# Scale rows ahead of a code transfer, and dequantization steps of 1024 columns in a new order on ScalarE and VectorE

### What does this kernel compute?

```python
x = x + ffn0(cond0(x))      # acts on the 128 tokens of each core
x = x + ffn1(lora_ffn(x))   # second layer
# cond0: x @ weight[id].T, weight 512x512, chosen by an index
# ffn0:  Wg, Wu (1792x512) and Wd (512x1792) are stored as int32 codes 0..15
w  = NF4_CODE[q] * absmax[block of 64]
h  = silu(x @ Wg.T) * (x @ Wu.T)
y  = h @ Wd.T
# lora_ffn: SwiGLU, inner size 1376, each projection with a rank-16 term by index
# ffn1: rows quantized to -127..127, SwiGLU of inner size 256, quantized again, down
```

### Which lines change?

`WHOLE` becomes empty, so groups 2 to 4 are split into two pieces of one unit each: there are 22 pieces where there were 19, and pieces are renumbered (piece p is half p % 2 of group p // 2). 154 steps take the place of 133: 78 on ScalarE and 76 on VectorE, where it was 67 and 66. The loads of `spread_f` and `scale_rows` go ahead of that of `code(2)`, which is the third half megabyte of codes. The two lists of steps are in a new order. The arithmetic of each column stays.

```diff
--- before.py
+++ after.py
@@ -65,7 +65,7 @@
 CODE_C = -32538662.0
 CODE_UNIT = 4.422100455264086e-08
 READ_LAST = I32
-WHOLE = range(2, 5)
+WHOLE = ()
 PIECES = tuple((g, h) for g in range(GROUPS) for h in ((None,) if g in WHOLE else (0, 1)))
 
 QUADS = -(-FT // 4)
@@ -279,10 +279,10 @@
 
             sp.dma_start(ring.bitcast(I32)[:, 0:HEAD + half(0)], first).then_inc(half_in[0], 16)
             sp.dma_start(code(1, I32), nf_q[0][:, half(0):2 * half(0)]).then_inc(half_in[1], 16)
-            sp.dma_start(code(2, I32), nf_q[1]).then_inc(half_in[2], 16)
             sp.dma_start(spread_f[:], spread).then_inc(spread_in, 16)
             sp.dma_start(scale_rows[:].rearrange("r (u n) -> r u n", u=SPREAD_UNITS), sc_rows.rearrange("u r n -> r u n")
                          ).then_inc(scale_rows_in, 16)
+            sp.dma_start(code(2, I32), nf_q[1]).then_inc(half_in[2], 16)
             sp.dma_start(code(3, I32), nf_q[2]).then_inc(half_in[3], 16)
             load_q(2)
             load_q(3)
@@ -373,79 +373,90 @@
             step(0, 0)
             step(0, 1)
             step(0, 2)
-            step(1, 1)
-            step(1, 2)
-            step(1, 3)
+            step(0, 3)
+            step(0, 4)
+            step(0, 5)
             step(1, 4)
-            step(2, 1)
-            step(2, 2)
+            step(1, 5)
+            step(1, 6)
             step(3, 0)
-            step(3, 1)
-            step(3, 2)
+            step(2, 4)
+            step(2, 5)
+            step(2, 6)
             step(4, 0)
-            step(4, 1)
-            step(4, 2)
+            step(3, 5)
+            step(5, 0)
             step(4, 3)
             step(4, 4)
-            step(4, 5)
+            step(5, 2)
             step(4, 6)
-            step(5, 5)
             step(6, 1)
+            step(5, 4)
+            step(7, 0)
+            step(6, 4)
+            step(5, 6)
+            step(6, 6)
+            step(7, 3)
+            step(8, 0)
+            step(9, 0)
+            step(7, 5)
             copy_y()
-            step(7, 0)
-            step(8, 0)
-            step(6, 3)
+            step(9, 2)
+            step(10, 0)
+            step(8, 4)
             silu_h(0)
-            step(6, 4)
-            step(7, 3)
-            step(8, 3)
+            step(8, 5)
+            step(10, 2)
+            step(9, 5)
+            step(10, 3)
+            step(11, 1)
             silu_h(1)
-            step(7, 5)
-            step(8, 4)
-            step(7, 6)
-            step(8, 5)
+            step(11, 2)
+            step(10, 5)
+            step(13, 0)
+            step(12, 0)
             silu_h(2)
-            step(8, 6)
-            step(10, 0)
-            step(9, 1)
-            step(11, 0)
+            step(13, 1)
+            step(12, 1)
+            step(11, 6)
+            step(13, 3)
             silu_h(3)
-            step(9, 3)
-            step(10, 3)
-            step(12, 0)
-            step(10, 4)
+            step(12, 3)
+            step(14, 1)
+            step(15, 0)
+            step(13, 6)
             silu_h(4)
-            step(11, 3)
-            step(13, 0)
-            step(10, 5)
-            step(13, 1)
-            step(12, 3)
+            step(14, 3)
+            step(15, 1)
+            step(14, 4)
+            step(16, 0)
             silu_h(5)
-            step(12, 4)
-            step(11, 6)
-            step(12, 5)
-            step(13, 4)
-            step(14, 0)
+            step(16, 1)
+            step(14, 6)
+            step(16, 3)
+            step(15, 5)
             silu_h(6)
-            step(13, 6)
-            step(14, 1)
-            silu_h(7)
-            step(14, 2)
-            step(16, 0)
-            step(15, 2)
-            step(14, 4)
-            step(15, 4)
-            step(16, 3)
-            step(15, 6)
             step(17, 0)
             step(16, 5)
             step(17, 1)
-            step(18, 0)
-            step(17, 3)
+            silu_h(7)
+            step(17, 2)
+            step(18, 1)
+            step(19, 0)
             step(17, 4)
-            step(17, 5)
-            step(17, 6)
+            step(19, 1)
+            step(18, 4)
+            step(20, 1)
+            step(19, 3)
             step(18, 6)
+            step(20, 2)
+            step(19, 5)
+            step(21, 1)
+            step(20, 4)
+            step(21, 3)
+            step(20, 5)
+            step(21, 5)
+            step(21, 6)
 
             act_.wait_ge(pe_t, 1)
             act_.activation(t_sb[:], ps[0:R_ROWS, T_BANK, 0:S], ACT.Copy, scale=0.5).then_inc(t_done, 1)
@@ -535,101 +546,111 @@
 
             indices()
             step(1, 0)
-            step(0, 3)
-            step(0, 4)
-            step(0, 5)
+            step(1, 1)
+            step(1, 2)
+            step(1, 3)
+            step(2, 0)
             step(0, 6)
-            step(2, 0)
+            step(2, 1)
+            step(2, 2)
+            step(2, 3)
             weights(0)
-            step(1, 5)
-            step(1, 6)
             weights(1)
-            step(2, 3)
-            step(2, 4)
-            step(2, 5)
-            step(2, 6)
-            weights(2)
+            step(3, 1)
+            step(3, 2)
             step(3, 3)
             step(3, 4)
-            step(3, 5)
+            weights(2)
+            step(4, 1)
+            step(4, 2)
             step(3, 6)
+            step(5, 1)
             weights(3)
-            step(5, 0)
-            step(5, 1)
-            step(5, 2)
+            step(4, 5)
+            step(6, 0)
             step(5, 3)
-            step(5, 4)
-            step(6, 0)
             weights(4)
+            step(6, 2)
+            step(6, 3)
+            step(5, 5)
+            step(7, 1)
+            step(6, 5)
+            step(7, 2)
             weights(5)
-            step(5, 6)
-            step(6, 2)
             weights(6)
+            step(7, 4)
+            step(8, 1)
+            step(9, 1)
+            step(8, 2)
+            step(7, 6)
+            step(8, 3)
             weights(7)
-            step(7, 1)
-            step(8, 1)
+            step(9, 3)
+            step(10, 1)
             h_mul(0)
-            step(7, 2)
-            step(8, 2)
-            step(6, 5)
-            step(7, 4)
-            step(6, 6)
+            step(9, 4)
+            step(8, 6)
+            step(11, 0)
+            weights(8)
+            step(9, 6)
+            step(10, 4)
+            weights(9)
             h_mul(1)
-            weights(8)
-            weights(9)
+            step(11, 3)
+            step(10, 6)
+            step(11, 4)
             weights(10)
             h_mul(2)
-            step(9, 0)
+            step(11, 5)
+            step(13, 2)
+            step(14, 0)
+            step(12, 2)
             weights(11)
-            step(10, 1)
-            step(9, 2)
-            step(10, 2)
             h_mul(3)
-            step(11, 1)
-            step(9, 4)
-            step(11, 2)
-            step(9, 5)
-            step(12, 1)
-            step(9, 6)
+            step(13, 4)
+            step(12, 4)
+            step(13, 5)
+            step(12, 5)
+            step(14, 2)
+            step(12, 6)
             h_mul(4)
             weights(12)
-            step(12, 2)
-            step(11, 4)
-            step(10, 6)
-            step(11, 5)
-            step(13, 2)
             weights(13)
+            step(15, 2)
+            step(14, 5)
+            step(15, 3)
             h_mul(5)
-            step(13, 3)
+            step(16, 2)
+            step(15, 4)
             weights(14)
-            step(12, 6)
-            step(13, 5)
+            step(16, 4)
+            step(15, 6)
+            h_mul(6)
             weights(15)
-            h_mul(6)
-            step(15, 0)
+            step(16, 6)
+            step(18, 0)
+            h_mul(7)
             weights(16)
-            h_mul(7)
-            step(15, 1)
-            step(14, 3)
-            step(16, 1)
+            step(17, 3)
+            step(18, 2)
+            step(20, 0)
             add_x(0)
-            step(15, 3)
-            step(16, 2)
-            step(14, 5)
-            step(15, 5)
-            step(14, 6)
-            step(16, 4)
+            step(18, 3)
+            step(17, 5)
+            step(19, 2)
+            step(17, 6)
+            step(18, 5)
             weights(17)
+            step(19, 4)
+            step(21, 0)
             weights(18)
-            step(16, 6)
-            step(17, 2)
+            step(20, 3)
+            step(19, 6)
+            step(21, 2)
             weights(19)
-            step(18, 1)
-            step(18, 2)
             add_x(1)
-            step(18, 3)
-            step(18, 4)
-            step(18, 5)
+            step(21, 4)
+            step(20, 6)
             weights(20)
             weights(21)
             add_x(2)
```

### Where does the old version spend its time?

The page is one execution under the profiler, slowest core; times in us unless marked ns, Lnnn a source line. Parts: engine busy times, 40 slices in busy tenths (PEclk is TensorE's granted clock), DMA queues, the critical chain, the costliest instruction groups (busy, mean ns, idle before and its releaser), DMA issues.

```text
span 134.6 us, 1782 instructions; the slowest of 8 cores (132.4 to 134.6 us)
## 1 busy us (share of the span) xinstructions
PE 108.2 (80%) x720; PEld 93.9 (70%) x720; DVE 90.6 (67%) x143; ACT 81.8 (61%) x91; POOL 13.9 (10%) x16
## 2 busy tenths in 40 slices
PE   0009800297999999959999999999999999997981
PEld 0005100297999999949999999999999734366971
DVE  0356999999999999999999995000000592289352
ACT  3698899999999999999999982000001300034200
POOL 0002100001840000000000000019900000000000
PEclk9999999999999888888888888888888888888887
DMA  3999999999999999999999999930000000000002
GB/s 94 255 284 335 320 307 302 331 348 312 271 302 283 317 377 292 367 349 347 328 305 329 330 291 330 319 138 0 0 0 5 0 0 0 0 0 0 0 0 78
DMA packets 7367, 27.75 MB, mean 206 GB/s; under 512 B 624, under 2 KB 1088, under 8 KB 6848
## 3 DMA queue, kind: packets, MB, share of 16 engines
q1 hardware_dynamic: 6976, 25.76, 59.6%
q0 software_dynamic: 384, 1.89, 4.6%
HBM read 27.39 MB, written 0.26 MB: 205 GB/s over the span
## 4 chain that ended last, share of the span: by engine, by line
PE 53%; DVE 19%; DMA 17%; ACT 6%; issue 2%; SPq 1%; DVEq 0%; POOLq 0%
PE ps L758 18%; PE ps L733 11%; DMA cond_f<-in_cond_w,index 10%; PE ps L820 9%; DVE ring L492 9%; DMA ring<-in_nf_q 7%; DVE ring L511 5%; PE ps L750 5%; ACT ring L359 4%; PE ps L718 3%; PE ps L862 2%; PE ps L775 2%; PE ps L812 1%; DVE quant L664 1%; PE ps L762 1%
## 5 line engine op out<-in xcount | busy, mean ns | idle before, releaser
L359 ACT ACTIVATE ring<-ring 128x1024 int32<-128x1024 int32 (+8 forms) x67 | 73.3, 1155 | 4.5 <-DMA ring<-in_first 2.0
L492 DVE TENSOR_SCALAR ring<-ring 128x1024 int32<-128x1024 int32 (+7 forms) x66 | 47.1, 745 | 2.7 <-DMA ring<-in_nf_q 1.7
L718 PE MATMUL ps<-yt,ring 128*128 128x128 f32 x224 | 28.9, 298 | 2.3 <-DVE ring L511 1.6
L718 PEld LDWEIGHTS ps<-yt,ring 128*128 128x128 f32 x224 | 28.4, 212 | 2.8 <-DVE ring L511 1.9
L758 PE MATMUL ps<-x1t,w1g 128*128 128x128 f32 x88 | 19.6, 310 | 0.0
L758 PE MATMUL ps<-x1t,w1u 128*128 128x128 f32 x88 | 19.4, 308 | 0.0
L758 PEld LDWEIGHTS ps<-x1t,w1g 128*128 128x128 f32 x88 | 15.7, 223 | 0.2
L758 PEld LDWEIGHTS ps<-x1t,w1u 128*128 128x128 f32 x88 | 15.7, 223 | 0.0
L733 PE MATMUL ps<-ht,ring 128*128 128x128 f32 x112 | 15.5, 308 | 0.1
L733 PEld LDWEIGHTS ps<-ht,ring 128*128 128x128 f32 x112 | 15.2, 223 | 0.3 <-issue 0.3
L750 PE MATMUL ps<-xt,cond_f 128*128 128x128 f32 x32 | 6.7, 404 | 9.8 <-DMA cond_f<-in_cond_w,index 9.8
(11 more groups left out here) (62 smaller groups left out, 69.7 us busy)
## 6 DMA issues: line engine op xcount, KB each, us to landing
ring<-in_nf_q SPq DMA_DIRECT2D x9, 1024.0 KB, 19.0
w1g<-in_w_g SPq DMA_DIRECT2D x4, 704.0 KB, 25.7
w1u<-in_w_u SPq DMA_DIRECT2D x4, 704.0 KB, 24.7
w1d<-in_w_d SPq DMA_DIRECT2D x2, 1280.0 KB, 25.7
scale_dn<-in_sc_dn SPq DMA_DIRECT2D x1, 1792.0 KB, 19.5
consts<-in_rows SPq DMA_DIRECT2D x1, 1152.0 KB, 16.2
ring<-in_nf_q SPq DMA_DIRECT2D x2, 512.0 KB, 7.5
wqg<-in_wq_gu SPq DMA_DIRECT2D x1, 1024.0 KB, 17.3
```

The source lines that it names most:

```text
L359: act_.activation(code(p, written), code(p, read), ACT.Copy, scale=a, bias=b).then_inc(step_done[p], 1)
L492: dve.tensor_scalar(code(p, written), code(p, read), a, b, ALU.mult, ALU.add).then_inc(step_done[p], 1)
L718: mm = pe.matmul(ps[:, GU_BANKS[j], (slot + g) * P:(slot + g + 1) * P], w[:, (2 * k + g) * P:(2 * k + g + 1) * P], yt[:, k, :], start=(k = ...
```

### What were the times without the change?

| What | Value |
|---|---|
| Time, median of 3 runs | 135.39 us (135.04 to 135.44) |
| Profiled execution, own time | 136.44 us |
| Its span, slowest core (core 0) | 134.6 us (all cores 132.4 to 134.6) |
| PE, DVE, ACT busy | 108.2, 90.6, 81.8 us |
| DMA moved | 27.75 MB |

### Did it help?

New time over old: 1.0083, so slower.

| What | Before | Changed |
|---|---|---|
| Median | 135.33 us (134.64 to 136.45, 20 runs) | 136.68 us (135.6 to 138.78, 20 runs) |
| Ratio of undisturbed runs | | 1.0083, 95% interval 1.0056 to 1.0111 |
| Profiled execution, span of its slowest core | 136.44 us, 134.6 us (core 0) | 136.67 us, 134.8 us (core 1) |
| Cores of that execution | 132.4 to 134.6 us | 132.1 to 134.8 us |

The changed kernel is slower by 0.8%, about 1.1 us. The two profiled executions don't show it: that of before was 1.1 us above its own median, that of the changed kernel lay on it. TensorE's granted clock over the span is either 0.96 to 1.0 or 0.84 to 0.92 on a core, and a core of the first kind ends some 8 us sooner, so cores are compared only with cores of the same kind ("full clock" and "low clock").

The account below looks back on a forecast made before the run. Dequantization was taken to bound the kernel until about 61 us, through the weights of units 12 and 13. Unit 13's gain of 0.7 us decided: 135.4 - 0.7 = 134.7 us, range 133.4 to 136.0.

Parts of the forecast that it names:

- The early scale rows take away most of VectorE's wait: At 8.8 us on VectorE: loading the scale rows earlier was to remove most of a 2.50 us wait.
- Piece 2 then lands a little later, and VectorE soon waits for that: After the early scale rows: the third half megabyte of codes lands a little later and VectorE waits; no separate size given.
- both engines together are about 1.5 unit steps ahead by 18 us: Start of the dequantization: ScalarE and VectorE together gain about 1.5 unit steps by 18 us, 0.6 to 0.7 us.
- The split itself costs about nothing: Whole-group steps split in two: 1.91 us against 2 x 0.975 on ScalarE, 1.23 against 2 x 0.62 on VectorE.
- Unit 13 decides: Weights near 61 us: unit 12 comes some 2 us sooner, unit 13 only about 0.7 us, which sets the gain.
- later weights stay ahead of TensorE: Behind unit 13, to 120 us: condition that TensorE, running almost without a gap, needn't wait for weights; no size given.
- The copy of y stands behind 21 unit steps: After the landing at 11.7 us: a stalled step could make TensorE wait; one microsecond gives 136.4 us; slower had 0.24.

### Why was the prediction wrong?

The prediction was 134.7 us, 0.7 us less than before, with 0.24 for slower; measured were 136.68 us, a ratio of 1.0083 (1.0056 to 1.0111).

**The main cause.** The scale rows, put ahead of piece 2 (the third half megabyte of codes), made piece 2 land about 0.95 us later, and the new lists of steps hand that lateness on to the end, on each core apart. In the new lists VectorE has only four steps of 512 columns ahead of piece 2, and ScalarE's next steps depend on VectorE's. Over the 40 cores of five profiled executions with the new lists and the rows first, TensorE's start of unit 14 (the first of the down product) rises by 1.01 us for each microsecond that piece 2 lands later. On the mean core piece 2 landed at 8.69 us and unit 14 began at 63.32 us there; in the two executions of the new lists with the codes first it was 7.75 and 62.55 us. A smaller cause, 0.5 us per core, is the late weights of unit 18: with one step of VectorE's list moved behind them the low cores took 132.96 us in place of 133.48. With both taken back, the loads and that step, the ratio to the kernel before was 0.9996 (0.9960 to 1.0031); with that step alone moved it was 1.0132 (1.0052 to 1.0212), on another chip. Measured against the kernel before on the same chip, the mean low core was 1.19 us behind with the changed kernel, 0.67 us behind with the step alone moved, and 0.31 us ahead with both taken back.

**"The early scale rows take away most of VectorE's wait": the wait went, but not by them.** The 2.50 us ahead of the first weights were gone in the changed kernel. They were nearly gone with the rows loaded late again, too (none on six of eight cores, 0.29 and 0.58 us on two). The new list has 6.5 unit steps ahead of the first weights where the old one has 3.5 (a unit step is 1024 columns; a step of 512 counts half, a whole one twice), and these steps fill the time. So within the new lists the early rows had next to nothing left to win.

**"Piece 2 then lands a little later, and VectorE soon waits for that", and "both engines together are about 1.5 unit steps ahead by 18 us", 0.6 to 0.7 us: this step failed.** The wait for piece 2 was foreseen but put at too little: it ate up what the order of the steps had won. In profiled executions unit 14 began at 62.55 us on the mean core with the new lists and the codes first, against 63.14 us with the old lists and the codes first (two executions each, on four chips): about 0.6 us won, near the size forecast. With the rows first as well it began at 63.32 us, and 0.8 us of it were lost again. Piece 2 is issued at 2.60 us in place of 1.65, as each of the two small loads holds SyncE's queue for 0.4 to 0.5 us, whatever its bytes (4 and 56 KB). VectorE stood 1.85 us for it on the mean core of one execution of the changed kernel. In one execution with the copy of y issued two steps earlier, piece 2 landed at 7.2 us on one core and at 11.4 us on another; both were at full clock, reached unit 14 4.44 us apart and ended 4.4 us apart. With the old lists the same new order of the loads cost the mean core 0.04 us (124.70 against 124.66 us): there VectorE really waited for the rows, and one wait took the other's place. Even so it spread the cores, with a standard deviation of 0.88 us in place of 0.60, and as the slowest core sets the time, the ratio was 1.0043 (1.0010 to 1.0076). The new lists spread too: 1.00 us over the 160 low cores of the changed kernel, 0.75 us over 96 with both causes taken back. On descriptor order the Trainium skill ("DMA: Bandwidth & Descriptors", section "Queues, rings and completion order") says that each DMA engine takes descriptors in ring order. No run here shows the order itself; the traces show that piece 2 took 5.8 to 6.3 us from issue to landing on the mean core of four executions with the small loads behind it, and 5.9 to 6.6 us in six with them ahead, so it came later by their issue and hardly by their 60 KB.

**"The split itself costs about nothing": held.** With the split alone, cores at the full clock took 124.60 us against 124.59, the others 132.51 against 132.29.

**"Unit 13 decides", its weights "only about 0.7 us" sooner: too small a part of the list.** In the profiled executions of the first measurement they ended at 60.33 us on the mean of eight cores, before at 60.64: 0.3 us sooner, in one execution each. A second trace of the changed kernel has 60.51 us, and one of the old lists with the split alone 60.16, so the two are about level there. But behind them stood more, and the prediction counted VectorE's steps only that far (52 against 50, without the steps of 512 columns; with them it is 54.5 against 53.5). It took for granted that "later weights stay ahead of TensorE". The lists in the diff say otherwise: ahead of the weights of unit 18 VectorE has 71.5 unit steps, against the equal of 67.5 before; ahead of those of unit 15 it has 58.5 against 56.5. The extra ones belong to later units. At full clock TensorE then waited 0.67, 0.47 and up to 0.94 us ahead of units 14, 15 and 18, where the old order has one wait of 0.49 us. With the loads put back alone, full-clock cores were still 1.07 us behind those of the kernel before (125.73 against 124.66 us), and the loss stands behind unit 14: from there to the end the mean core took 63.05 us, against 61.55 us with the old lists. At low clock the waits are smaller: ahead of unit 18, 0.2 us on three of eight cores in the first measurement's trace, 0.27 to 0.90 us on six of eight in a second trace. With one of the four extra steps moved, that wait was gone on all eight cores.

**"The copy of y stands behind 21 unit steps", named as the way to the slower side: the mechanism was there, but it was not the main cause.** On the slowest core TensorE waited 3.30 us for that copy, ran unit 0 with a granted clock of 0.57 between 35 and 40 us (1.2 GHz for most of it), and held ScalarE 1.03 us at the first silu. With the first silu one step later the hold was gone, and the ratio still 1.0161 (1.0072 to 1.0250); with the copy two steps earlier it was 1.0173 (1.0069 to 1.0277).

**What stays open.** How the loss in the first measurement divides between the two causes on that chip wasn't measured; the shares come from two others, and the two kernels that give the share of the loads ran on different chips. With the loads alone put back the low cores were not behind the kernel before (132.68 against 133.35 us, on one chip), so it isn't shown that unit 18's step had to be moved as well to undo the loss at low clock. The full-clock cores were behind, as said. That fits a slower TensorE, for which late weights come less late; how much the order of the steps costs at each level was not separated further. A rival is left for a part of the 1.1 us: of the kernel before only one execution of the first measurement has its cores on record, all eight low. If others had fewer low cores, their slowest core was picked from fewer, as on the second chip. Whether the waits ahead of units 14 and 15 could be ordered away wasn't tried.

### What carries over to other kernels?

When two engines run fixed lists on shared pieces, count the steps ahead of every hand-over down to the last, not only up to the one that waits now: the four extra steps ahead of unit 18 show in no trace of the old kernel, and moving one of them gave back 0.5 us. Before moving a load forward to end a wait, look whether the new order of steps has already filled that wait. A list placed close against one landing passes its lateness on to the end (here 1.01 us for each microsecond), on each core apart, and the slowest of eight cores pays the worst one: keep some independent steps ahead of a landing that varies. And a small load in front of a large one costs its issue (here 0.4 to 0.5 us each), so put it there only if the large one isn't waited for.

### What did the runs show of the hardware?

- The start of a load's issue and its landing moved together: issued 0.95 us later, a half megabyte landed at 8.4 to 9.1 us on the mean core of six executions, against 7.5 to 7.9 us in four. The quarter megabyte issued at 1.2 us, just ahead of the loads that changed places, landed at 5.0 to 5.2 us with the small loads behind it and at 5.3 to 5.7 us with the half megabyte behind it.

- The granted clock of TensorE differed between pairs of cores of one die. In one execution of the split alone, cores 0, 1 and 4 to 7 had 0.979 to 1.000 and took 123.6 to 125.6 us, cores 2 and 3 0.901 and 0.886 and took 131.9 and 132.1 us:

```profile
core 1: 124.2 us, clock 0.986
core 2: 131.9 us, clock 0.901
core 3: 132.1 us, clock 0.886
core 4: 124.5 us, clock 1.000
```

- The lower level is 0.81 of full speed in the stretches behind 75 us (cores 2 and 3 of the execution above), where cores 0 and 1 had 1.00. The Trainium skill ("TensorE: Matmul & The Clock Gate", Part 1) tells of a limiter that takes a whole die to 13/16 of the clock, which is 0.81. The level agrees; here it took pairs of cores and not the die.
- How often that level came differed by chip and perhaps by kernel: on the second chip of the experiments 38 of 88 cores of before had the full clock and 28 of 64 with the split alone, but 2 of 48 of the changed kernel and none of 48 with unit 18's step moved. On the first chip of the experiments it was 114 of 136 of before and 90 of 96 with the old lists and the rows first; with the new lists 40 of 48 with the silu moved, 40 of 48 with the copy of y moved, and 28 of 56 with the loads put back. Whether the new lists bring the lower level on is open.
